# Gathering a quarter of the relation rows with GpSimd in a two-layer graph network kernel

## The edit

The relations' rows go to memory once, in float32 (`relf_d`, 200 rows of 129). For the second edge tile of every odd unit the five products are left out, and GpSimd gathers the relations' rows by the edges' kinds and has the transfer add them into `cs` after ScalarE's copy. These transfers stand in GpSimd's order 20 units behind its own gathers of source rows. The kinds of unneeded slots aren't compared. All pieces of the softmax, and the aggregation, come three units later. The column of kinds for the gathers is turned once, by three transposes.

```diff
-LAG = 15
+LAG = 18
+RELS = 20
...
+            def gathers_rel(u, e):
+                return e == 1 and u % 2 == 1
+
+            def rels_landed(k):
+                return 16 * sum(u % 2 for j in range(k % 3, k + 1, 3) for u in range(*SMB[j]))
...
+                sp.dma_start(relf_d[0:P, :], relw[:, 0, :]).then_inc(k_relf, 16)
+                sp.dma_start(relf_d[P:R, :], relw[0:RB, 1, :]).then_inc(k_relf, 16)
...
+                def relations(u):
+                    if not valid(u) or not gathers_rel(u, 1):
+                        return
+                    if u == 1:
+                        pool.wait_ge(k_relf, 32)
+                        pool.wait_ge(k_typs, 1)
+                    pool.wait_ge(s_cs, u + 1)
+                    pool.sem_inc(L1.turns, 1)
+                    j = column(u, 0) - u // TU * TU
+                    nc.gpsimd.indirect_dma_start(out=cs[:, u % CR, 1, 0:C], out_offset=None, in_=relf_d,
+                                                 in_offset=bass.IndirectOffsetOnAxis(ap=typ_t[:, j:j + 1], axis=0),
+                                                 compute_op=ALU.add).then_inc(rels_in[SM_OF[u] % 3], 16)
...
                 for u in range(NU):
                     gather(L1, x, u)
+                    relations(u - RELS)
+                for u in range(NU - RELS, NU):
+                    relations(u)
...
-                    after = {0: 1, 1: 2, 2: 3, 3: 4, 4: 5, 5: 6, 6: 7}[piece]
+                    after = {0: 4, 1: 5, 2: 6, 3: 7, 4: 8, 5: 9, 6: 10}[piece]
...
                         dve.wait_ge(s_cs, hi)
+                        dve.wait_ge(rels_in[k % 3], rels_landed(k))
...
+                    to, of = ot[:, q % 2, :, 0:n], tyr[:, q % TB, 0:n]
+                    if n > SLOTS:
+                        to = to.rearrange("p i (a s) -> p i a s", s=2 * SLOTS)[:, :, :, 0:SLOTS + P]
+                        of = of.rearrange("p (a s) -> p a s", s=2 * SLOTS)[:, :, 0:SLOTS + P]
                     for i in range(3):
-                        last = v.tensor_scalar(ot[:, q % 2, i, 0:n], tyr[:, q % TB, 0:n], kcol[:, i:i + 1], None, ALU.is_equal)
+                        last = v.tensor_scalar(to[:, i], of, kcol[:, i:i + 1], None, ALU.is_equal)
...
-                    if s - 4 in SM_END:
-                        exponentials(SM_END[s - 4])
+                    if s - 7 in SM_END:
+                        exponentials(SM_END[s - 7])
...
                         mm(to, th[:, u % 2, e * P:(e + 1) * P], w1a[:, :], start=True, stop=False)
-                        mm(to, th[:, u % 2, SLOTS + e * P:SLOTS + (e + 1) * P], w1b[:, :], start=False, stop=False)
+                        last = mm(to, th[:, u % 2, SLOTS + e * P:SLOTS + (e + 1) * P], w1b[:, :], start=False, stop=gathers_rel(u, e))
+                        if gathers_rel(u, e):
+                            continue
                         for part_ in range(3):
                             mm(to, ot[:, u // QU % 2, 0, edges], relk[:, part_, :], start=False, stop=False)
...
-                    if s - 1 in SM_END:
-                        scores_to_rows(SM_END[s - 1])
-                    if s - 6 in SM_END:
-                        weights_to_columns(SM_END[s - 6])
+                    if s - 4 in SM_END:
+                        scores_to_rows(SM_END[s - 4])
+                    if s - 9 in SM_END:
+                        weights_to_columns(SM_END[s - 9])
```

More of the change, by code:

```diff
@@ L498, in gnn_two_layers @@
     tab_d = nc.dram_tensor("tab_d", (W, 3), f32, kind="Internal").ap()
+    relf_d = nc.dram_tensor("relf_d", (R, D + 1), f32, kind="Internal").ap()
     scan_d = nc.dram_tensor("scan_d", (NU * UE, 4 * P), f32, kind="Internal").ap()
@@ L530, in gnn_two_layers @@
         idx_t = sb("idx_t", [P, UE * NU], u32)
+        typ_t = sb("typ_t", [P, NU], u32)
         plc_t = sb("plc_t", [P, UE * NU], f32)
@@ L580, in gnn_two_layers @@
         k_relx, k_relk = sem("k_relx"), sem("k_relk")
+        k_typ, k_typT, k_typs, k_relf = sem("k_typ"), sem("k_typT"), sem("k_typs"), sem("k_relf")
         x_in = Ring(sem, "x_in", XS, 32)
@@ L717, in _ @@
                         last.then_inc(turned_, 1)
+                pe.wait_ge(k_typ, 1)
+                for k in range(TC):
+                    last = nc.tensor.transpose(t_p[:, 0, k * TU:(k + 1) * TU], pl[:, k, 0, 0:P], ident[0:TU, 0:TU])
+                last.then_inc(k_typT, 1)
                 pe.wait_ge(k_bad, 1)
@@ L809, in _ @@
                 v.tensor_reduce(bad[0:TU, 1:2], over.rearrange("p j k -> p (j k)"), AX, ALU.add).then_inc(k_bad, 1)
+                v.tensor_copy(pl[:, :, 0, 0:P], gwin[:, :, 1, 0:P, 2]).then_inc(k_typ, 1)
                 tables_of(1)
@@ L852, in gnn_two_layers @@
             scn_in = Ring(sem, "scn_in", 2, 16)
+            rels_in = [sem(f"rels_in{k}") for k in range(3)]
             s_turn, s_ev, s_selT, s_oh, s_c, s_cs, s_lr = (sem(name) for name in ("turn", "ev", "selT", "oh", "c", "cs", "lr"))
@@ L1202, in _ @@
                     v.tensor_copy(plc_t[:, j * TC * TU:(j + 1) * TC * TU], y_p[:, j, 0:TC * TU])
+                dve.wait_ge(k_typT, 1)
+                v.tensor_copy(typ_t[:, :], t_p[:, 0, 0:NU]).then_inc(k_typs, 1)
                 rel_parts()
```

## The computation

```python
def reference(x, src, dst, edge_type_200, rel, W1, b1, w2):
    # x: 100000 x 128; 50000 edges, sorted by dst; 200 relations; W1: 384 x 128
    h = relu(layernorm(x))
    triple = concatenate([h[src], h[dst], rel[edge_type_200]], axis=1)
    c = triple @ W1 + b1
    b = leaky_relu(c @ w2, 0.01)
    ex = exp(b - segment_max(b, dst)[dst])
    alpha = ex / segment_sum(ex, dst)[dst]
    x = x + leaky_relu(segment_sum(c * alpha[:, None], dst), 0.01)
    h = relu(layernorm(x))
    agg = segment_sum(h[src], dst)
    return x + where(deg > 0, agg, h)
```

## Baseline

| | us |
|---|---|
| median of 3 runs | 1759.3 (1757.87 to 1760.82) |
| profiled execution, its own time | 1757.32 |
| its span | 1753.4 |
| TensorE matmul busy | 1447.5 (83%) |
| VectorE busy | 1462.2 (83%) |
| ScalarE busy | 1372.7 (78%) |
| GpSimd busy | 1270.6 (72%) |

### Profiler output for the unedited kernel

One profiled execution on the slowest core, in us unless ns is written; L12 is line 12 of the kernel. 1 busy time (PEld: TensorE's weight loads), 2 busy tenths in 40 slices (PEclk: granted clock), 3 DMA queues, 4 the chain that ended last, 5 costly groups with the idle time before them and its releaser, 6 DMA issues.

```text
span 1753.4 us, 35310 instructions
## 1 busy us (share of the span) xinstructions
PE 1447.5 (83%) x11607; PEld 1303.0 (74%) x11607; DVE 1462.2 (83%) x4119; ACT 1372.7 (78%) x3579; POOL 1270.6 (72%) x1069
## 2 busy tenths in 40 slices
PE   1589999999999999999999944676677667767777
PEld 0589999999999999999999933555555555555555
DVE  5669999999999999999998865777777777777776
ACT  0579898888989898989898815777777777777777
POOL 4778888878778888887884027777777777777772
PEclk9989999999999999999999977999989999999989
DMA  3654666566666666666665772566767666767544
GB/s 103 193 135 131 183 176 185 171 182 173 178 170 176 174 175 173 175 173 174 174 172 151 206 196 75 163 186 183 197 186 195 184 189 186 197 173 201 146 111 123
DMA packets 466034, 297.82 MB, mean 170 GB/s; under 512 B 32562, under 2 KB 434796, under 8 KB 465850
## 3 DMA queue, kind: packets, MB, share of 16 engines
q1 hardware_dynamic: 431098, 243.13, 49.6%
q0 software_dynamic: 34752, 52.43, 11.3%
HBM read 208.14 MB, written 104.34 MB: 178 GB/s over the span
## 4 chain that ended last, share of the span: by engine, by line
PE 51%; POOL 12%; DVE 10%; ACT 9%; issue 9%; DMA 7%; POOLq 0%; SPq 0%; DVEq 0%; ACTq 0%
POOL xe L984 12%; PE c_p L1341 7%; PE c_p L1342 6%; DMA xe<-x_d,idx_t 6%; PE t_p L1327 6%; PE c_p L1344 5%; ACT cs L1265 5%; PE t_p L1326 4%; PE y_p L1367 3%; PE y_p L1369 3%; PE y_p L1370 3%; PE y_p L1368 3%; PE t_p L1329 3%; PE t_p L1328 3%; ACT cs L1268 3%
## 5 line engine op out<-in xcount | busy, mean ns | idle before, releaser
L984 POOL DMA_INDIRECT xe<-in_x,idx_t x522 | 726.5, 1392 | 188.8 <-issue 155.0
L984 POOL DMA_INDIRECT xe<-x_d,idx_t x522 | 525.6, 1007 | 253.6 <-issue 140.6
L1048 DVE BATCH_NORM_STATS2 st<-xn 128x6 f32<-128x256 f32 x784 | 306.6, 418 | 173.1 <-DMA xe<-x_d,idx_t 154.2
L1265 ACT ACTIVATE cs<-xn,nbias,rstd 128x128 f32<-128x128 f32 x783 | 326.3, 479 | 17.3 <-DVE nbias L1082 17.3
L1265 ACT ACTIVATE an<-xn,nbias,rstd 128x128 f32<-128x128 f32 x783 | 326.6, 482 | 1.0 <-DVE nbias L1082 1.0
L1268 ACT ACTIVATE ae<-xe,nbias,rstd 128x128 f32<-128x128 f32 x522 | 226.2, 482 | 0.0
L1268 ACT ACTIVATE cs<-xe,nbias,rstd 128x128 f32<-128x128 f32 x522 | 225.4, 479 | 0.0
L1341 PE MATMUL c_p<-w1a,th 128*128 128x129 f32 x1044 | 216.7, 289 | 0.0
L1048 DVE BATCH_NORM_STATS2 st<-xe 128x6 f32<-128x256 f32 x522 | 214.7, 411 | 0.0
L1342 PE MATMUL c_p<-w1b,th 128*128 128x129 f32 x1044 | 203.3, 277 | 0.0
L1162 DVE TENSOR_SCALAR sel<-row,plc_t,alpha 128x256 f32<-128x256 bf16 x522 | 188.5, 401 | 3.4
(11 more groups left out here) (177 smaller groups left out, 3656.8 us busy)
## 6 DMA issues: line engine op xcount, KB each, us to landing
xn<-in_x SPq DMA_DIRECT2D x130, 384.0 KB, 6.5
x_d<-xn SPq DMA_DIRECT2D x130, 384.0 KB
xn<-x_d SPq DMA_DIRECT2D x130, 384.0 KB, 4.6
out<-xn SPq DMA_DIRECT2D x130, 384.0 KB
plr<-place_d SPq DMA_DIRECT2D x65, 256.0 KB, 3.8
tyr<-types_d SPq DMA_DIRECT2D x65, 256.0 KB, 5.6
xe<-in_x,idx_t POOLq DMA_INDIRECT x522
xe<-x_d,idx_t POOLq DMA_INDIRECT x522
```

The costliest lines, as they stand in the source:

```text
L984: nc.gpsimd.indirect_dma_start(out=xe_of(L, u)[:, e, :], out_offset=None, in_=a, in_offset=bass.IndirectOffsetOnAxis(ap=idx_t[:, j:j + 1], ...
L1048: return v.bn_stats(st[:, j % 2, c:c + 2, :].rearrange("p c t -> p (c t)"), rows_.rearrange("p r d -> p d r"))
L1265: a(own[:, i, :], xs_of(L, u)[:, i, :], ACT.Relu, bias=nbias[:, j % 2, c:c + 1], scale=rstd[:, j % 2, c:c + 1])
```

## On the chip

The edit cost 9.7% of the run time.

The changed kernel takes 1928.1 us (median of 8 runs, 1926.83 to 1930.91) against 1758.21 us before (8 runs), a ratio of 1.0966 with a 95% interval of 1.0954 to 1.0978: 170 us slower. The forecast was 1885 us, between 1835 and 1945 us.

The account below looks back on a forecast made before the run. GpSimd was taken to bound the first layer: 120 relation transfers add 156 us, less 33.8 us of slack, about 122 us, with ten others some 126 us over 1758.21 us, giving 1885 us, 8 times in 10 between 1835 and 1945 us.

Parts of the forecast that it names:

- TensorE full, and 39 us to be had from it: First layer: TensorE busy 399.57 of 400 us; leaving five products (0.30 us) out of 130 tiles gives it back 39 us.
- GpSimd becomes the limit: First layer: with 130 indirect transfers added, GpSimd sets the time, and TensorE's 39 us are then worth nothing.
- The price of a relation transfer, 1.30 us with its gap: On GpSimd, first layer: 0.99 us gather floor plus about 0.30 us issue gap; 120 transfers add 156 us.
- The stretch of the gathers, taken as fixed: First-layer gathers on GpSimd: about 0.42 us times four per pair of units, fixed by VectorE's work, not slack.
- The slack, 33.8 us: GpSimd's only real slack in the first layer's stretch, 33.8 us, subtracted from the 156 us of added transfers.
- price of a pair of units: GpSimd, first layer: 5 x 1.30 + 4 x 0.42 = 8.2 us a pair, where it now takes 7.06 us.
- the tail: The ten relation transfers beyond the 120, stretched a little too, raise about 122 us to some 126 us.
- VectorE's two operations on 768 floats: First layer: GpSimd's long gathers lie beside these; a gather of 2.03 us holds one of 0.94 us.
- The softmax three steps later only lengthens the drain.: End of the first layer: the later softmax lengthens the drain by some microseconds; the second layer stays as it is.
- The rival forecast, about 1725 us: First layer: elastic stretch or cheap issue, GpSimd fits 6.5 us into 6.8 us a pair; faster by over 0.2%: 0.10.

## Looking back

### Why the prediction held, and where its sum was off

The main cause of the 170 us is GpSimd's time per pair of units. It was nearly full before the change, 392 of the 400 us from 500 to 900 us with its issue gaps, and each indirect transfer of relation rows holds it for 1.88 us in the mean and 0.30 us of issue gap. In the changed kernel its busy time and gaps fill 1026 of 1031 us, and its last gather of source rows starts 168 us later. With the same transfers made into a spare buffer that no engine waits for, and with every product back on TensorE, the kernel took 1926.14 us, against 1928.1 us for the changed kernel and 1758.2 us before. With neither transfers nor products it took 1723.13 us, and with every product, no transfer and the later softmax 1777.85 us. The transfers alone are thus worth 148 us with the products made (1926.14 against 1777.85 us), and 209 us with them left out (1928.1 against 1723.13 us). Such differences are taken from the ratios to the kernel before as it ran beside each run (1758.2 to 1763.0 us), so they can lie a few us off the plain differences.

**TensorE full, and 39 us to be had from it.** Right about the engine, and in part lucky in the number. Without the five products and without transfers the kernel was 39 us faster, but that run also had the later softmax, which cost 15 us where it was run with all products; from there the relief was 54 us, and it includes VectorE's fewer comparisons. With the transfers none of it is left, since TensorE idles 48 us in 400.

**GpSimd becomes the limit.** Right, and it was to be read before the change: two gathers of 1.42 us with gaps of 0.30 us made 3.45 us of the 3.53 us that a unit took. GpSimd's 72% on the page hid this, because issue gaps aren't counted as busy and the second layer was averaged in.

**The price of a relation transfer, 1.30 us with its gap.** This is the term of the sum that was most mis-sized. It was taken from the floor of the gathers of source rows, 0.99 us, but a transfer that adds takes 1.565 us at the least. With a plain write in its place the floor was 0.947 us and the kernel took 1860.69 us, 73 us less by the ratios. In the loop 120 such transfers cost 260 us with their gaps, where 156 us were forecast; 69 us of the difference are the higher floor, (1.565 - 0.992) x 120, and the rest is stretch.

**The stretch of the gathers, taken as fixed.** This was off the other way. The gathers' mean fell from 1392 to 1244 ns, 77 us in sum. The relation transfers took up part of it, 41 us above their floor: (1.877 - 1.565) x 130. All stretch above the floors went from 726.5 - 522 x 0.992 = 209 us to 172 us. VectorE's standing still, 135.6 us from 200 to 1050 us, may be why it fell; that wasn't tried.

**The slack, 33.8 us.** This was misread. It is the idle time of GpSimd, in the kernel before, that ended when ScalarE had normalised gathered rows (us, times):

```profile
  ACT ae L1268: 33.8, 60
```

Each of the 60 waits holds an issue gap of 0.30 us that no added work can fill, 18 us in all. Of the 163.8 us idle in front of 479 gathers, 20 us are more than the gaps. In the changed kernel the idle time in front of the gathers fell by 16 us. The forecast's own price of a pair of units, 8.2 us against 7.06 us, would have given 137 us in 120 pairs, where it reckoned with 122 us; the difference is this slack.

Together: 260 - 77 - 16 = 167 us, the 168 us seen, where 156 - 34 = 122 us and a few for the tail were forecast. The errors are +104 us for the price, -77 us for the stretch and +18 us for the slack; the first two partly cancelled, which is luck, and so the time fell within the range.

**What the stretch comes from.** The prediction laid it to VectorE's two operations on 768 floats. The timelines of the kernel before, from 200 to 1000 us, bear that out: 206 gathers with neither beside them took 1.09 us in the mean and 1.36 us at the most, 210 with one beside them 1.80 us. Of the two, one was tried. With the slope of the pair (two inputs from SBUF, 0.94 us) replaced by statistics with one input that keep VectorE as busy, the changed kernel took 1880.23 us, 51 us less, the same as with the operation cut to 16 floats (1881.75 us). The Trainium skill, in "SBUF — State Buffer", section "Who interferes with whom", says that a VectorE instruction with two inputs from SBUF contends with a GpSimd instruction that reads SBUF. The runs agree, if an indirect transfer, which takes its row numbers from a tile in SBUF, counts as such an instruction: GpSimd's transfers took 53.5 us less with the one-input form. The statistics also write less than the slope, but the second layer speaks against that as the cause: there VectorE adds 768 floats with one input from PSUM and writes 768, and the gather beside it takes 1.00 us. The two rows, from the kernel before:

```profile
1223.14 0.94 DVE L1198 TENSOR_TENSOR xn<-xn,t_p 128x768 f32<-128x768 f32 x1
...
1223.65 1.00 POOL L984 DMA_INDIRECT xe<-x_d,idx_t  x1 [0.30 <-issue]
```

No gather of the second layer takes over 1.2 us. In the changed kernel some gathers are stretched without either operation beside them, so the two aren't the whole account there.

**"The softmax three steps later only lengthens the drain."** Wrong. With it and the set-up alone (the relations' rows to memory and three transposes) the kernel took 1777.85 us, 15 us more than before, while the drain behind the last gather became shorter (97 to 85 us) and the last gather started 29 us later. The gathers' mean rose from 1392 to 1477 ns. In the changed kernel the drain stayed at 98 us. Whether the later softmax or the set-up slows the gathers stays open.

**The rival forecast, about 1725 us.** By it the stretch is elastic or the transfer cheap to issue, and GpSimd gets through a pair of units in 6.8 us. The gathers' stretch does give a little, but the transfer was dearer than the gather, and the pair took (1111.6 - 100.7) / 120 = 8.4 us.

### What to carry to other kernels

Before work goes to an engine that looks idle, count its time in the stage where the work lands, with issue gaps and with the stretch of its instructions there against their shortest form. An engine at 72% of the page was at 98% of its stage. Price a new kind of transfer apart from the kinds in the trace, and when a new wait shows on one engine, run the new work once with nobody waiting for it: if the time stays, the wait isn't the cost.

### What the runs showed of the hardware that was not expected

- An indirect transfer of 128 rows that adds into SBUF holds GpSimd 1.565 us at the least in the changed kernel (1.53 us in the runs with the slope changed), and 0.947 us as a plain write of the same rows.
- The Trainium skill, in "DMA: Bandwidth & Descriptors", section "Anatomy of one DMA — SWDGE (gpsimd) path", calls the generation of descriptors small and variable. In these traces the row of a transfer on GpSimd lasts 0.95 to 1.57 us at the least with 0.30 us behind it, and these rows set the time of the first layer of the changed kernel; which part of a row is that generation, they don't show.
- With the softmax three units later and a small set-up, and the same gathers on GpSimd, their mean rose from 1392 to 1477 ns, 44 us in sum. Which of the two does it wasn't separated.
